# Three float32r products in place of each float32 product of the expert layer

## The chip, the cores and the metric

The program runs on all 8 cores of one Trainium2 chip. Each core takes half of the queries of one of four sequences (two cores share a sequence). The metric is the device time of the slowest core in microseconds. The engines of a core are TensorE (PE, matrix products; PEld is its weight loads), VectorE (DVE), ScalarE (ACT), GpSimd (POOL) and SyncE (SP, which issues most DMAs). Each engine has its own queue and works it off in order; they meet at semaphores.

## The reference

Two transformer layers of the form `x = x + layernorm(f(layernorm(x)))`, four sublayers in all, x of 4 x 1024 tokens by 256:

- causal attention of 16 heads with 16 dimensions each,
- a mixture of 16 experts for the first 256 tokens: `silu(x @ gate) * (x @ up) @ down`, 176 hidden features per expert, 4 experts per token,
- causal attention with a linear position bias,
- a linear layer with binarised weights.

All of it is in float32. The change lies in the second sublayer.

## The kernel before

The kernel is written per engine: each stage has one function for each of `sync`, `scalar`, `vector`, `gpsimd` and `tensor`, and an engine's program is these functions one after the other. Their order inside is written out by hand.

The expert stage (`experts`, from line 1320) takes all 256 tokens at once. The 16 x 176 hidden features are cut into 22 chunks of 128 features, counted by f. For chunk f:

- SP loads two pieces of weights, `w_in[f]` (gate and up, 128x512, 256 KB) and `w_down[f]` (128x256, 128 KB), into one of 11 slots (lines 1345 to 1347). The chunks 0 to 3 are loaded during attention, 4 to 10 when attention is over, then come 32 small DMAs of position rows for layer 1 (line 613), then the chunks from 11 on, each when the chunk 11 before it has been used.
- PE makes gate and up (line 1486): for each of the two, two float32 products of 128x128 by 128x256, added up in PSUM. The trace shows a float32 product as two records (two passes). A bfloat16 product (line 1493) spreads each token's share of the expert over the features.
- ACT takes silu of the gate (line 1386).
- DVE multiplies it by up (line 1433, the gate product) and by the share (line 1439, the share product).
- PE adds the chunk's part of the down product to the sums (line 1504), two float32 products, two chunks later (`LAG`).

Between these steps other work is placed by chunk number: the reciprocal of the softmax denominators of attention's second half (DVE, chunk 2, line 1212), POOL's store of them to DRAM (line 1219), their broadcast load (line 1224) and the scaling of the heads (line 1231); the output projection of that half (PE, chunk 6, line 1286; it waits for the scaling) with its moments (DVE, chunk 7) and additions (chunks 9 and 10); the moments, norms and transposes for layer 1 and a copy of binary weights (chunks 11 to 14); and layer 1's projections of queries and keys for the second half of the tokens (chunks 15 to 20). These last use ACT and DVE in turn: ACT rounds a product to float32r (`round`), DVE takes the rest (`lower`), PE selects the head pairs from both (`select`, line 900), and ACT and DVE copy the results (`leave`) into `kT` and `qT`. The second half of the tokens goes to the upper halves of the columns of `kT` and `qT1`; the lower halves are written after the expert stage.

float32r is a float32 number cut to fewer bits, which PE multiplies in a single pass; an engine that writes a tile of that type rounds.

Of the kernel before, what the change touches and what calls it, by code (L numbers as in the profile page):

```python
# [11 lines left out]

# [294 lines left out]
def sandwich(nc, io, out):  # L307
    with ExitStack() as ctx:
# [68 lines left out]
        sb("beside_qT1", [P, NG * PAIRS * C // 4])  # L377
# [942 lines left out]
def experts(nc, sem, io, t, out0, project1):  # L1320
# [8 lines left out]
    xT = normT[:, 0, 0:DC * tokens].rearrange("p (c t) -> p c t", c=DC)  # L1329
# [9 lines left out]
     hidden_done, act_done, down_done, binary_turned, binaryT_done, sums_left, x_done) = (sem("e_" + name) for name in (  # L1339
         "owners_loaded", "norm_done", "transposed", "normT_done", "share_turned", "shareT_done", "in_made",  # L1340
         "share_made", "gate_done", "hidden_done", "act_done", "down_done", "binary_turned", "binaryT_done",
         "sums_left", "x_done"))
    t.update(sums_left=sums_left)

# [18 lines left out]
    def sync(sp):  # L1363
        sp.wait_ge(out0.prob_used, out0.blocks)
        for f in range(FIRST_IN_FLIGHT, slots):
            load(sp, f)
        t["position_rows"](sp)
        for f in range(slots, chunks):
            sp.wait_ge(in_made, f - slots + 1)
            sp.wait_ge(down_done, f - slots + 1)  # L1370
            load(sp, f)
# [9 lines left out]
    def scalar(act):  # L1381
        for f in range(chunks):
            act.wait_ge(in_made, f + 1)
# [9 lines left out]
            if 0 <= f - AT_SELECT < HALF - 1:  # L1393
                project1.round(act, f - AT_SELECT + 1)

    def vector(dve):
# [13 lines left out]
        dve.wait_ge(transposed, 1)  # L1410
        nc.vector.tensor_copy(normT[:, 0, 0:DC * tokens], turned[:, 0:DC * tokens]).then_inc(normT_done, 1)
        for f in range(chunks):
            if f == AT_INVERT:
                out0.invert(dve, 1)
# [31 lines left out]
            if f == AT_VALUES:  # L1446
                project1.take_values(dve, 0)
        dve.wait_ge(down_done, chunks)
# [12 lines left out]
    def tensor(pe):  # L1461
# [18 lines left out]
        def gate_up(f):  # L1480
            pe.wait_ge(weights_arrived[f % slots], 32 * (f // slots + 1))
            if f >= 2:
                pe.wait_ge(hidden_done, f - 1)
            for which in range(2):
                for c in range(DC):
                    last = nc.tensor.matmul(products[:, f % 2, which], w_in[f % slots][:, which, c, :], xT[:, c],  # L1486
                                            start=c == 0, stop=c == DC - 1, skip_group_check=True)
# [8 lines left out]
        def down(f):  # L1496
            pe.wait_ge(act_done, f + 1)
# [5 lines left out]
            for s in range(nt):  # L1503
                last = nc.tensor.matmul(sums[:, s], hiddenT[:, f % 3, s * P:(s + 1) * P], w_down[f % slots],  # L1504
                                        start=False, stop=f == chunks - 1, skip_group_check=True)
# [250 lines left out]
```

## Time and profile before

| | |
|---|---|
| time, median of 3 runs | 413.47 us (413.16 to 414.32) |
| profiled execution, its own time | 411.8 us |
| its span on the slowest core (core 4; all cores 405.4 to 410.0) | 410.0 us |
| busy: PE / DVE / ACT / POOL | 347.0 / 251.3 / 165.5 / 78.4 us |
| first gate product record of chunk 0 (L1486) | 185.02 us |
| share product of the last chunk, 21 (L1439) | 274.41 us |
| moments of the sums of the experts (L464) | 276.97 us |

All readings are of core 4, in microseconds from the start of its span. The profiled execution is one of many: its time is not the median, so a change is worked out against 411.8 us and then carried over to 413.47 us. A busy time counts an engine's own instructions; records of PE overlap, since products are pipelined.

### The profile page before, as it was taken

How to read it: one execution, taken by the hardware profiler on the slowest of the kernel's cores; microseconds unless marked ns; L12 is line 12 of the kernel's file. 1: busy time of each engine (PE TensorE's matmuls, PEld its weight loads, DVE VectorE, ACT ScalarE, POOL GpSimd, SP SyncE). 2: the span in 40 equal slices, each digit the busy share in tenths (PEclk: the TensorE clock that was granted, in tenths of full speed). 3: DMA queues.
4: the chain of work that ended last, by engine and by line, in shares of the span. 5: the costliest groups of instructions: out<-in, count | busy, mean ns of one | idle time of the engine just before them, and what ended most of it. 6: DMA issues, size and time to landing. Idle time of an engine off the chain costs nothing.

```text
span 410.0 us, 6762 instructions; the slowest of 8 cores (405.4 to 410.0 us)
## 1 busy us (share of the span) xinstructions
PE 347.0 (85%) x2725; PEld 201.1 (49%) x2725; DVE 251.3 (61%) x439; ACT 165.5 (40%) x227; POOL 78.4 (19%) x150
## 2 busy tenths in 40 slices
PE   0599957999899899989979999998977599999834
PEld 0355534544334343436767776586643344544533
DVE  1755697888898993063316723436369488882563
ACT  1163412566666668871101132213320357668112
POOL 4648160041101024221130200001000000000064
PEclk9999995999999999999989999998896599999968
DMA  6251000010000602008653400000020000000001
GB/s 185 62 148 53 2 2 2 4 31 16 18 2 19 180 10 64 15 1 232 159 200 117 115 0 2 0 2 0 0 53 0 3 3 2 3 4 2 0 2 51
DMA packets 14909, 18.09 MB, mean 44 GB/s; under 512 B 4269, under 2 KB 10221, under 8 KB 14878
## 3 DMA queue, kind: packets, MB, share of 16 engines
q1 hardware_dynamic: 13214, 15.48, 13.5%
q0 software_dynamic: 1664, 2.17, 2.2%
q8 instruction: 22, 0.36, 0.4%
q14 instruction: 9, 0.07, 0.1%
HBM read 15.22 MB, written 0.66 MB: 39 GB/s over the span
## 4 chain that ended last, share of the span: by engine, by line
PE 66%; DVE 13%; ACT 7%; DMA 5%; issue 4%; POOL 3%; SPq 1%; POOLq 0%; DVEq 0%; ACTq 0%
PE psum L1080 11%; DVE tops L1124 8%; PE psum L1486 7%; PE psum L1067 7%; PE psum L1023 7%; PE psum L883 7%; ACT prob L1101 6%; PE psum L1046 5%; PE psum L900 4%; PE psum L927 4%; PE psum L1504 4%; PE psum L1286 3%; DMA x<-in_x 2%; DMA inverses<-den 2%; DMA qT<-topT 1%
## 5 line engine op out<-in xcount | busy, mean ns | idle before, releaser
L1101 ACT ACTIVATE prob<-psum 128x1024 f32<-128x1024 f32 (+3 forms) x128 | 110.3, 892 | 91.9 <-PE psum L1067 90.8
L1124 DVE TENSOR_REDUCE tops<-psum 128x2 f32<-128x1024 f32 (+3 forms) x120 | 132.9, 1149 | 23.5 <-PE psum L1046 23.1
L1080 PE MATMUL psum<-prob,val 128*32 128x512 f32 (+7 forms) x640 | 61.6, 465 | 0.9 <-ACT prob L1101 0.9
L1046 PE MATMUL psum<-kT,qT 64*128 64x512 f32 (+3 forms) x288 | 59.4, 439 | 3.1 <-DVE tops L1124 1.9
L1067 PE MATMUL psum<-qT,kT 64*128 64x512 f32 (+7 forms) x320 | 57.5, 399 | 2.5 <-DVE tops L1124 1.5
L480 POOL TENSOR_SCALAR shifted<-moments 128x1 f32<-128x1 f32 (+2 forms) x23 | 5.5, 238 | 189.6 <-DVE moments L467 189.1
L1023 PE MATMUL psum<-later_keys,eyes 64*128 64x256 bf16 (+2 forms) x288 | 29.4, 286 | 9.8 <-DVE tops L1124 4.9
L1023 PE MATMUL psum<-earlier_queries,eyes 64*128 64x128 bf16 (+2 forms) x384 | 28.1, 226 | 9.8 <-DMA qT<-topT 6.6
L1046 PEld LDWEIGHTS psum<-kT,qT 64*128 64x128 f32 x288 | 28.6, 204 | 15.6 <-ACT prob L1101 6.1
L1386 ACT ACTIVATE prob<-psum 128x256 f32<-128x256 f32 x22 | 8.5, 384 | 64.7 <-PE psum L1486 64.7
L1067 PEld LDWEIGHTS psum<-qT,kT 64*128 64x128 f32 x320 | 28.5, 193 | 12.4 <-DVE tops L1124 7.1
L1158 POOL DMA_DIRECT2D norm<-heads x32 | 15.9, 504 | 90.1 <-ACT heads L1110 90.0
L1023 PEld LDWEIGHTS psum<-earlier_queries,eyes 64*128 64x128 bf16 x384 | 11.3, 96 | 43.4 <-ACT prob L1101 15.0
L883 PE MATMUL psum<-normT,w_qkv 128*128 128x512 f32 (+2 forms) x80 | 30.2, 511 | 1.9 <-ACT normT L818 1.9
L1433 DVE TENSOR_TENSOR prob<-prob,psum 128x256 f32<-128x256 f32 x22 | 9.3, 421 | 32.2 <-ACT prob L1386 32.2
L1486 PE MATMUL psum<-normT,prob 128*128 128x256 f32 x112 | 26.9, 383 | 0.0
L670 DVE SCALAR_TENSOR_TENSOR parts<-psum,b_qk,parts 128x512 fp32r<-128x512 f32 (+2 forms) x20 | 11.7, 587 | 21.8 <-ACT parts L829 21.6
L464 DVE BATCH_NORM_STATS2 stats<-psum 128x6 f32<-128x256 f32 x18 | 7.1, 420 | 27.8 <-PE psum L1286 22.2
L900 PE MATMUL psum<-parts,select 64*128 64x512 f32 (+2 forms) x160 | 22.8, 379 | 1.3 <-DVE parts L670 0.5
L1486 PEld LDWEIGHTS psum<-normT,prob 128*128 128x128 f32 x112 | 20.9, 190 | 3.3 <-issue 0.5
L1080 PEld LDWEIGHTS psum<-prob,val 128*32 128x32 f32 x640 | 13.4, 108 | 17.2 <-issue 11.8
L829 ACT ACTIVATE parts<-psum,b_qk 128x512 fp32r<-128x512 f32 (+2 forms) x20 | 11.2, 560 | 26.3 <-PE psum L883 26.3
(115 smaller groups left out, 411.8 us busy)
## 6 DMA issues: line engine op xcount, KB each, us to landing
prob<-in_w_in SPq DMA_DIRECT2D x14, 256.0 KB, 3.2
prob<-in_w_down SPq DMA_DIRECT2D x14, 128.0 KB, 3.8
w_qkv<-in_w_qkv SPq DMA_DIRECT2D x2, 768.0 KB, 8.2
w_qkv<-in_w_in SPq DMA_DIRECT2D x6, 256.0 KB, 4.3
x<-in_x SPq DMA_DIRECT2D x2, 512.0 KB, 6.4
norm<-heads POOLq DMA_DIRECT2D x32, 32.0 KB, 1.8
scratch<-in_w_down SPq DMA_DIRECT2D x8, 128.0 KB, 4.4
normT<-inverses POOLq DMA_DIRECT2D x4, 256.0 KB, 5.1
```

The lines of the kernel that those rows point to most:

```text
L883: last = nc.tensor.matmul(psum[:, product_bank(i), 0:width(i)].rearrange("p (s q) -> p s q", q=q), t["w_qkv"][:, layer, c, m * P:(m + 1) * ...
L900: last = nc.tensor.matmul(psum[:, bank + half, here], t["select"][halves[half], a, kind].rearrange("p h b d -> p (h b d)").bitcast(F32R), ...
L927: last = nc.tensor.matmul(values_bank(v, s), normT[:, u, c * C + s * P:c * C + (s + 1) * P], t["w_qkv"][:, layer, c, 2 * D:3 * D], start=c ...
L1023: nc.tensor.matmul(psum[:, slot_bank(s) + half, 0:per * width].rearrange("p (a c) -> p a c", a=per)[:, :, here], t["eyes"][at, part], tabl ...
L1046: last = nc.tensor.matmul(psum[:, slot_bank(s) + half, (a - a0) * keys:(a - a0 + 1) * keys], qT[halves[half], g, qc, a, j * P:(j + 1) * P] ...
L1067: last = nc.tensor.matmul(psum[:, slot_bank(s) + half, (a - a0) * (q1 - q0):(a - a0 + 1) * (q1 - q0)], kT[halves[half], g, a, kb * P:(kb + ...
L1080: last = nc.tensor.matmul(accs[h * VW:(h + 1) * VW, k % 2, q0 - qc * C:C], val[:, g, kb, h * VW:(h + 1) * VW], prob[:, v % PROBS, h // 2, ...
L1101: nc.scalar.activation(prob[:, v % PROBS, a0:a0 + per, :, 0:q1 - q0].rearrange("p a h q -> p h a q"), psum[:, slot_bank(s):slot_bank(s) + ...
L1124: nc.vector.reduce_max(tops[:, k, 0 if masked else 1, :, a0:a0 + per, j], psum[:, slot_bank(s):slot_bank(s) + 2, 0:per * keys] .rearrange( ...
L1158: pool.dma_start(t["headsT"][at:at + HD, qc, g // 2, :], heads[h * VW:h * VW + HD, heads_at[k], :])\
L1486: last = nc.tensor.matmul(products[:, f % 2, which], w_in[f % slots][:, which, c, :], xT[:, c], start=c == 0, stop=c == DC - 1, skip_group ...
L1504: last = nc.tensor.matmul(sums[:, s], hiddenT[:, f % 3, s * P:(s + 1) * P], w_down[f % slots], start=False, stop=f == chunks - 1, skip_gro ...
```

## The change

The products of the expert stage go from one float32 product to three float32r products each. For a product of w and x, both are split into a rounded part and a rest, `w = w0 + w1`, `x = x0 + x1`; PE adds up w0 x0, w0 x1 and w1 x0. The product of the two rests is left out.

- ACT rounds (copies into a float32r tile) and DVE subtracts: x once, `w_in` of chunk f+2 and `w_down` of chunk f in each chunk, and the hidden features of chunk f-1. The copy of x to `normT` on DVE is replaced by x's rounding on ACT and subtraction on DVE.
- The parts lie in the lower halves of `kT` (`in_part`, three chunks deep, and x), of `qT1` (`down_part`, three deep) and in a room beside `qT1` (`hidden_parts`, two deep).
- PE's `gate_up` waits for `in_lowered` instead of the weights, `down` for `hidden_lowered` and `down_lowered`. Their products are 12 and 6 instead of 4 and 2.
- SP waits, before it loads chunk 6, until the broadcast loads of the inverses of both halves are over (`inverse_loaded`).

```diff
-    xT = normT[:, 0, 0:DC * tokens].rearrange("p (c t) -> p c t", c=DC)
+    kT, qT = t["kT"], t["qT"][1]
+    hidden_parts = t["beside_qT1"][:].rearrange("p (b k t) -> p b k t", k=2, t=tokens)
...
+    def wide(n):
+        return kT[:, n // PAIRS, n % PAIRS, 0:2 * DC * P]
+
+    def in_part(f, part):
+        return wide(2 * (f % 3) + part)
+
+    def x_part(part):
+        return wide(2 * 3 + part)
+
+    def down_part(f, part):
+        n = 2 * (f % 3) + part
+        return qT[:, n // PAIRS, 0, n % PAIRS, 0:D]
+
+    def flat(w):
+        return w.rearrange("p w c f -> p (w c f)")
+
+    def round_in(act, f):
+        act.wait_ge(weights_arrived[f % slots], 32 * (f // slots + 1))
+        if f >= 3:
+            act.wait_ge(in_made, f - 2)
+        nc.scalar.copy(in_part(f, 0).bitcast(F32R), flat(w_in[f % slots])).then_inc(in_rounded, 1)
+
+    def lower_in(dve, f):
+        dve.wait_ge(in_rounded, f + 1)
+        nc.vector.tensor_tensor(in_part(f, 1).bitcast(F32R), flat(w_in[f % slots]), in_part(f, 0), ALU.subtract)\
+            .then_inc(in_lowered, 1)
+
+    def round_down(act, f):
+        if f >= 3:
+            act.wait_ge(down_done, f - 2)
+        nc.scalar.copy(down_part(f, 0).bitcast(F32R), w_down[f % slots]).then_inc(down_rounded, 1)
+
+    def lower_down(dve, f):
+        dve.wait_ge(down_rounded, f + 1)
+        nc.vector.tensor_tensor(down_part(f, 1).bitcast(F32R), w_down[f % slots], down_part(f, 0), ALU.subtract)\
+            .then_inc(down_lowered, 1)
+
+    def round_hidden(act, f):
+        act.wait_ge(act_done, f + 1)
+        if f >= 2:
+            act.wait_ge(down_done, f - 1)
+        nc.scalar.copy(hidden_parts[:, f % 2, 0].bitcast(F32R), hiddenT[:, f % 3]).then_inc(hidden_rounded, 1)
+
+    def lower_hidden(dve, f):
+        dve.wait_ge(hidden_rounded, f + 1)
+        nc.vector.tensor_tensor(hidden_parts[:, f % 2, 1].bitcast(F32R), hiddenT[:, f % 3], hidden_parts[:, f % 2, 0],
+                                ALU.subtract).then_inc(hidden_lowered, 1)
 
...
     def sync(sp):
         sp.wait_ge(out0.prob_used, out0.blocks)
         for f in range(FIRST_IN_FLIGHT, slots):
+            if f == FIRST_IN_FLIGHT + 2:
+                sp.wait_ge(out0.inverse_loaded, 16 * DC * 2)
             load(sp, f)
         t["position_rows"](sp)
...
     def scalar(act):
+        round_in(act, 0)
+        act.wait_ge(transposed, 1)
+        nc.scalar.copy(x_part(0).bitcast(F32R), turned[:, 0:DC * tokens]).then_inc(x_rounded, 1)
+        round_in(act, 1)
         for f in range(chunks):
+            if f:
+                round_hidden(act, f - 1)
+            if f + 2 < chunks:
+                round_in(act, f + 2)
+            round_down(act, f)
             act.wait_ge(in_made, f + 1)
...
+        round_hidden(act, chunks - 1)
...
-        dve.wait_ge(transposed, 1)
-        nc.vector.tensor_copy(normT[:, 0, 0:DC * tokens], turned[:, 0:DC * tokens]).then_inc(normT_done, 1)
+        lower_in(dve, 0)
+        dve.wait_ge(x_rounded, 1)
+        nc.vector.tensor_tensor(x_part(1).bitcast(F32R), turned[:, 0:DC * tokens], x_part(0), ALU.subtract).then_inc(normT_done, 1)
+        lower_in(dve, 1)
         for f in range(chunks):
+            if f:
+                lower_hidden(dve, f - 1)
+            if f + 2 < chunks:
+                lower_in(dve, f + 2)
+            lower_down(dve, f)
             if f == AT_INVERT:
...
+        lower_hidden(dve, chunks - 1)
...
         def gate_up(f):
-            pe.wait_ge(weights_arrived[f % slots], 32 * (f // slots + 1))
+            pe.wait_ge(in_lowered, f + 1)
             if f >= 2:
                 pe.wait_ge(hidden_done, f - 1)
             for which in range(2):
-                for c in range(DC):
-                    last = nc.tensor.matmul(products[:, f % 2, which], w_in[f % slots][:, which, c, :], xT[:, c],
-                                            start=c == 0, stop=c == DC - 1, skip_group_check=True)
+                for n, (c, w, x) in enumerate(product(range(DC), range(2), range(2))):
+                    if w and x:
+                        continue
+                    at = (which * DC + c) * P
+                    last = nc.tensor.matmul(products[:, f % 2, which], in_part(f, w)[:, at:at + P].bitcast(F32R),
+                                            x_part(x)[:, c * tokens:(c + 1) * tokens].bitcast(F32R),
+                                            start=n == 0, stop=n == 4 * DC - 2, skip_group_check=True)
             last.then_inc(in_made, 1)
...
         def down(f):
-            pe.wait_ge(act_done, f + 1)
+            pe.wait_ge(hidden_lowered, f + 1)
+            pe.wait_ge(down_lowered, f + 1)
...
             for s in range(nt):
-                last = nc.tensor.matmul(sums[:, s], hiddenT[:, f % 3, s * P:(s + 1) * P], w_down[f % slots],
-                                        start=False, stop=f == chunks - 1, skip_group_check=True)
+                for h, w in ((0, 0), (0, 1), (1, 0)):
+                    last = nc.tensor.matmul(sums[:, s], hidden_parts[:, f % 2, h, s * P:(s + 1) * P].bitcast(F32R),
+                                            down_part(f, w).bitcast(F32R), start=False, stop=f == chunks - 1 and h == 1,
+                                            skip_group_check=True)
             last.then_inc(down_done, 1)
```

## Rows read from the trace of the kernel before

**Rows 1.** the page's part 4: the chain that ended last, shares by engine

```profile
PE 66%; DVE 13%; ACT 7%; DMA 5%; issue 4%; POOL 3%; SPq 1%; POOLq 0%; DVEq 0%; ACTq 0%
```

**Rows 2.** windows: stretch, length, busy PE, PEld, DVE, ACT, POOL (instructions), PEclk, DMA, GB/s

```profile
210.60:214.10 3.50, 3.50 (x16) 3.01 (x15) 1.96 (x8) 0.00 (x0) 0.94 (x2) 0.90 0.88 310
...
214.90:237.55 22.65, 22.65 (x103) 17.48 (x103) 14.98 (x43) 2.94 (x8) 2.44 (x5) 1.00 0.36 105
```

**Rows 3.** timeline, one chunk: start, length, engine, line, operation, tiles, form, count, [idle]

```profile
195.51 0.42 DVE L1439 TENSOR_TENSOR prob<-prob,psum 128x256 f32<-128x256 f32 x1
...
195.72 1.89 PE L1486 MATMUL psum<-normT,prob 128*128 128x256 f32 x8
...
197.75 1.13 PE L1504 MATMUL psum<-scratch,prob 128*128 128x256 f32 x4
```

**Rows 4.** chain of waits in order of time: start, length, what, count

```profile
237.44 0.87 PE psum L870 x8
...
22.87 1.13 PE psum L900 x7
```

**Rows 5.** timeline: instructions of ACT and DVE like the added ones

```profile
51.04 0.41 ACT L851 ACTIVATE x_own<-w_ffn 128x256 f32<-128x256 f32 x1
51.35 0.19 ACT L851 ACTIVATION_READ_ACCUMULATOR x_own<-w_ffn 128x1 f32 x1
...
182.41 0.59 ACT L1110 COPY heads<-psum 128x512 f32<-128x512 f32 x1 [0.86 <-PE psum L1080]
183.01 1.28 ACT L1386 ACT_TABLE_LOAD   x1
...
219.88 0.75 DVE L1316 TENSOR_TENSOR x<-x,scratch 128x256 f32<-128x256 f32 x2
```

**Rows 6.** timeline: inverses of attention's first half and of its second

```profile
153.58 0.60 POOL L1219 DMA_DIRECT2D inverses<-den  x1
...
161.10 1.28 POOL L1231 TENSOR_TENSOR norm<-norm,normT 128x512 f32<-128x512 f32 x1 [4.19 <-DMA normT<-inverses]
...
190.40 0.55 DVE L1212 RECIPROCAL den<-den 128x64 f32<-128x64 f32 x1
...
191.24 0.60 POOL L1219 DMA_DIRECT2D inverses<-den  x1 [5.93 <-DVE den L1212]
```

**Rows 7.** timeline of SP: first position DMA, loads of chunks 11 and 12

```profile
192.80 0.40 SPq L614 DMA_DIRECT2D pos_k<-in_pos_k  x1
...
206.31 0.35 SPq L1346 DMA_DIRECT2D w_ffn<-in_w_in  x1
...
207.24 0.36 SPq L1346 DMA_DIRECT2D w_qkv<-in_w_in  x1
```

**Rows 8.** view of line 1347, the loads of w_down: issue to landing

```profile
DMA to landing us min/median/max: 2.5/4.1/6.6
```

**Rows 9.** timeline: share products 0, 6, 7, 14, 15, 21; moments of sums

```profile
187.92 0.42 DVE L1439 TENSOR_TENSOR prob<-prob,psum 128x256 f32<-128x256 f32 x1
...
204.51 0.42 DVE L1439 TENSOR_TENSOR prob<-prob,psum 128x256 f32<-128x256 f32 x1
...
215.64 0.42 DVE L1439 TENSOR_TENSOR prob<-prob,psum 128x256 f32<-128x256 f32 x1
...
237.08 0.42 DVE L1439 TENSOR_TENSOR prob<-prob,psum 128x256 f32<-128x256 f32 x1
...
240.95 0.42 DVE L1439 TENSOR_TENSOR prob<-prob,psum 128x256 f32<-128x256 f32 x1
...
274.41 0.42 DVE L1439 TENSOR_TENSOR prob<-prob,psum 128x256 f32<-128x256 f32 x1
...
276.97 0.76 DVE L464 BATCH_NORM_STATS2 stats<-psum 128x6 f32<-128x256 f32 x2 [2.15 <-PE psum L1504]
```

**Rows 10.** timeline of PE: the output projection's first record

```profile
207.25 0.39 PE L1267 MATMUL psum<-bias_rows,ones_b 65*128 65x512 bf16 x1 [2.38 <-POOL norm L1231]
```

**Rows 11.** windows, as rows 2: the stretch behind it

```profile
207.90:211.30 3.40, 3.40 (x9) 2.52 (x8) 0.58 (x2) 0.00 (x0) 0.00 (x0) 0.50 0.89 299
```

More of the change, by code:

```diff
@@ L11 @@
 from contextlib import ExitStack
+from itertools import product
 import numpy as np
@@ L376, in sandwich @@
         t["pos_q"] = sb("pos_q", [P, DC, PAIRS, C], BF16)
-        sb("beside_qT1", [P, NG * PAIRS * C // 4])
+        t["beside_qT1"] = sb("beside_qT1", [P, NG * PAIRS * C // 4])
         t["turned_heads"], t["weighted"] = (t[name][:].rearrange(form).rearrange("p (g t) -> p g t", t=C) for name, form in (
@@ L1338, in experts @@
     (owners_loaded, norm_done, transposed, normT_done, share_turned, shareT_done, in_made, share_made, gate_done,
-     hidden_done, act_done, down_done, binary_turned, binaryT_done, sums_left, x_done) = (sem("e_" + name) for name in (
+     hidden_done, act_done, down_done, binary_turned, binaryT_done, sums_left, x_done, x_rounded, in_rounded, in_lowered,
+     down_rounded, down_lowered, hidden_rounded, hidden_lowered) = (sem("e_" + name) for name in (
          "owners_loaded", "norm_done", "transposed", "normT_done", "share_turned", "shareT_done", "in_made",
@@ L1341, in experts @@
          "share_made", "gate_done", "hidden_done", "act_done", "down_done", "binary_turned", "binaryT_done",
-         "sums_left", "x_done"))
+         "sums_left", "x_done", "x_rounded", "in_rounded", "in_lowered", "down_rounded", "down_lowered", "hidden_rounded",
+         "hidden_lowered"))
     t.update(sums_left=sums_left)
+    def wide(n):
[4 more added lines that the diff above has]
+        return wide(2 * 3 + part)
```

## The prediction

> **What bounds the kernel now.** I read the chain of waits first: 66% of the span is TensorE (PE) [rows 1]. Then the expert stage by windows: from 214.90 to 237.55 us PE is busy for all 22.65 us, DVE for 14.98 and ACT for 2.94 [rows 2]. Then one chunk in order of time [rows 3]. The 8 records of gate and up (four float32 products, two passes each) last 1.89 us, the 4 of down 1.13. From one chunk's share product on DVE (L1439) to the next it is 3.00 us: 195.51 to 204.51 over three chunks [rows 3, 9]. So PE bounds a chunk, and ACT (one silu) and DVE (two products of 0.42 us) follow it.
>
> **The new loop.** The change shortens PE's part and gives ACT three copies and DVE three subtractions per chunk. All queues run in order, so the order inside a chunk decides. ACT: round_hidden(f-1), round_in(f+2), round_down(f), silu(f). DVE: lower_hidden(f-1), lower_in(f+2), lower_down(f), other work, gate product(f), share product(f). round_hidden(f-1) waits for share product(f-1). Each lower waits for its round. So round_in(f+2), though two chunks early for PE, stands behind a wait for the chunk just ended, and gate product(f) stands behind lower_in(f+2). That closes a loop from share product to share product which PE is not part of.
>
> Its price, with 0.04 us per hand-over between engines (an estimate from the gaps after an ACT or PE end in this stage):
> - round_hidden, 128x256 from SBUF: 0.41, but ACT's next instruction starts 0.31 after it (51.04, 51.35) [rows 5]: 0.31.
> - round_in, 128x512: 0.59 as the copy of heads [rows 5]; taken 0.60.
> - lower_in, 128x512 with two SBUF operands: no row. Two of 128x256 in a row last 0.75, the second starting 0.33 after the first [rows 5]. One of double width saves a start: 0.60 to 0.75; taken 0.65, nearer the row's streaming part.
> - lower_down 0.33, gate product 0.42, its own semaphore 0.03, share product 0.42 [rows 3, 5].
> Sum: 0.04+0.31+0.60+0.04+0.65+0.33+0.42+0.03+0.42 = **2.84 us**, bounds 2.75 to 3.0. silu(f) ends before lower_down does and isn't on it.
>
> **PE's part.** gate/up become 12 and down 6 single-pass products of 256 columns. A full 128-row weight load with a short product comes every 0.87/8 = 0.109 us [rows 4]; that is the lower price. From above: seven 64-row float32r products of 512 columns, two side by side, take 1.13 us [rows 4], so a pair 0.28 to 0.32, about 0.15 for 256 columns; a full-height one may take two passes like float32, 0.216 (1.73/8). I take 0.109, as the loads are the same. Then 18 x 0.109 = 1.96 against 12 x 0.216 = 2.59: 0.63 less per chunk, and PE's chunk is 3.00 - 0.63 = 2.37 us. That lies under the loop's 2.84, so **the loop takes PE's place** and a clean chunk gains 0.16 us, not 0.63.
>
> **What was hidden comes out.** DVE's other work (moments, adds, the copy of binary weights, normalising) stands between lower_down and gate product in chunks 7 and 9 to 14. Under PE's 3.00 us it cost nothing. In the loop it adds in full: 1.96 us in chunk 7 (window 210.60 to 214.10) and 14.98 - 16 x 0.42 = 8.26 us in chunks 9 to 14 [rows 2].
>
> **SP's new wait.** Loads of chunks 6 to 10 now wait until the inverses of the second half are loaded. These start with the reciprocal in DVE's chunk 2, POOL's store 0.84 us after it starts (190.40, 191.24), and in the quiet first half from store to multiply 7.5 us (153.58 to 161.10) [rows 6]. After the wait a load is two issues, the first 0.35 long, and lands 2.5 us or more after the second (median 4.1) [rows 7, 8]: 2.95 with the gaps. ACT wants chunk 6 in its chunk 4. The 32 position DMAs, which follow load 10 on SP, take 206.31 - 192.80 = 13.5 us and five loads 5 x 0.93 [rows 7], so load 11 is late too. PE's own wait for the scaled heads (2.38 us, then 3.4 us at a granted clock of 0.50, the 1.2 GHz level) [rows 10, 11] goes, as chunk 6 comes after the inverses.
>
> **Start.** ACT makes four copies of 512 and one of 256 columns ahead of the first silu: 4 x 0.59 + 0.41 - 4 x 0.10 = 2.4 us from 183.0, some 0.7 waiting for the transposes of x (estimate), then the table load of 1.28 that used to stand at 183.01 in idle time [rows 5]. 183.0+2.4+0.7+1.28 = 187.4, silu and gate product: share product(0) starts at 188.3 instead of 187.92 [rows 9].
> The Trainium skill (ScalarE: Activation LUTs, What ACT_TABLE_LOAD costs) speaks against moving it: besides the 1283 ns load it counts a drain of about 1380 ns. No run here has an instruction close enough behind a load to show that. By it the sum would be 1.4 us more.
>
> **The sum, by starts of the share product (L1439), before in brackets [rows 9].**
> - Chunk 3: 188.3 + 3 x 2.84 + 0.55 (reciprocal) = 197.4 [195.51].
> - Reciprocal's end in chunk 2: 188.3 + 2.84 + 0.42 + 1.97 (loop up to lower_down) + 0.55 = 194.1. Inverses: + 0.3 + 7.5 = 201.9. Chunk 6's weights: + 3.0 = 204.9. ACT would have been ready at 197.4 + 0.42 + 0.35 = 198.2: **6.7 us of standstill**.
> - Chunk 4: 204.9 + 2.07 (rest of the loop) = 207.0; chunk 6: 212.6 [204.51].
> - Chunk 7: + 2.84 + 1.96 + 0.4 (PE's two projections end late) = 217.8 [215.64]. The old kernel spent 11.1 us between these two, so most of the lag goes here.
> - Chunk 8: 220.7. Load 11: 201.9 + 4.65 + 13.5 + 2.95 = 223.0; ACT is ready at 221.5: 1.5 more.
> - Chunk 14: 223.0 + 2.07 + 5 x 2.84 + 8.26 = 247.5 [237.08]; chunk 15: 250.4 [240.95].
> - Chunks 16 to 21 carry layer 1's projections and selections, 5 to 6 us of PE each: there PE, with the hand-overs of leave and round, bounds again. 33.46 - 6 x 0.63 = 29.7: chunk 21 at 280.1 [274.41].
> - End: share product 0.42, round_hidden, lower_hidden, six products 0.66, PE's drain 0.27 and hand-overs: 2.3, so 282.4 [276.97].
> **+5.4 us.** The rest of the program is unchanged and moves along. The profiled execution took 411.8 us (span 410.0): 417.2; on the median of 413.47: **418.9 us**.
>
> At nothing: the regions taken (first halves of kT, qT1 and the room beside it) are not written until after this stage, and no instruction waits for them; the copies' waits for a free part (in_made, down_done) are met a chunk earlier, since PE then waits for the loop. If PE is late they cost PE's chunk, 2.37.
>
> **Rivals.**
> - *The other side: PE stays the bound*, ACT and DVE really running two chunks ahead. For it: ACT is idle for most of the stage. Price: 22 x 0.63 = 13.9 and PE's wait of 2.4 saved, about 3.7 of standstill for chunk 6's weights: 400.9. It decides when the loop is under 2.37 us; against it is the order in the code. 0.06.
> - *The late loads don't hold ACT up* (chunk 6 lands by 198.2, 6.7 us sooner): 418.9 - 6.7 - 1.5 = 410.7. Against: 7.5 us in a quiet stretch. 0.08.
> - *The same loop, smaller by its bounds*, and more gained in chunks 16 to 21: near 413.5. 0.08.
> - *PE's clock falls* to 0.50 in the thinned chunks, as after the 2.4 us gap [rows 10, 11]: PE's chunk is then 18 x 0.218 + 0.5 = 4.4 us, 1.6 above the loop in the six clean chunks: 428.5. Against: gaps of a clean chunk are 0.5 us. 0.08.
> - *The change does not do what it says*: a full-height float32r product costs 0.216 like one pass of float32. From 0.138 on (18 x 0.138 + 0.41 = 2.9) PE binds; at 0.216 a chunk is 4.3: 22 x 1.28 less the wait of 4.5 that is hidden: 437. 0.04.
> - The forecast: 0.66, own range 415 to 424.
>
> Within 0.3% (412.2 to 414.7) is what a measurement can't tell from no change. Slower: 0.66 + 0.08 + 0.04 = 0.78; the same 0.08; faster 0.14. The range of 413 to 427 leaves out the two fast cases and the far ends of the slow ones.
>
> **What would show it.** Right: ACT's idle time ahead of round_hidden ended by DVE's share product; DVE never idle long between lower_in and gate product; share products 2.8 us apart in clean chunks; PE idle inside chunks, waiting for DVE; one gap of 6 us or more ended by a weight DMA in chunk 4. Wrong: PE without gaps at 2.4 us per chunk, float32r products over 0.14 us apart, or chunk 6's weights there in time.

## The result and the profile after

The changed kernel takes 425.7 us (median of 4 runs, 421.6 to 444.5) beside 413.3 us of the kernel before on the same chip: ratio 1.026, 95% interval 1.020 to 1.031. The forecast was 418.9 us, range 413 to 427. In the run of 444.5 us, and in five of the thirteen runs of the kernel before with filling products (further below), four cores had a mean granted clock of 0.78 to 0.89, so the medians from here on leave these out (424.7 us for the changed kernel, 11.4 us above the kernel before), while the ratios leave out more, every run that lies 1.5% or more above the fastest of its kernel.

The profiled execution took 426.7 us. Its slowest core is core 7, not core 4. First its chain that ended last, shares by engine:

```profile
PE 55%; DVE 17%; ACT 10%; SPq 5%; DMA 5%; issue 4%; POOL 2%; POOLq 0%; ACTq 0%; DVEq 0%
```

PE had 66% [rows 1]. DVE, ACT and now SP's queue have taken over a part of the path. What they took shows in the timeline of one clean chunk on core 4 (start, length, engine, line, operation, tiles, form, count, idle time before and its releaser):

```profile
218.33 0.42 DVE L1510 TENSOR_TENSOR prob<-prob,psum 128x256 f32<-128x256 f32 x1
...
218.78 0.41 ACT L1390 CAST beside_qT<-prob 128x256 fp32r<-128x256 f32 x1 [0.94 <-DVE prob L1510]
219.10 0.61 ACT L1369 CAST kT<-prob 128x512 fp32r<-128x512 f32 x1
219.22 0.42 DVE L1394 TENSOR_TENSOR beside_qT<-prob,beside_qT 128x256 fp32r<-128x256 f32 x1 [0.47 <-ACT beside_qT L1390]
219.62 0.40 ACT L1379 CAST qT<-prob 128x256 fp32r<-128x256 f32 x1
219.74 0.69 DVE L1373 TENSOR_TENSOR kT<-prob,kT 128x512 fp32r<-128x512 f32 x1
...
220.35 0.42 DVE L1383 TENSOR_TENSOR qT<-prob,qT 128x256 fp32r<-128x256 f32 x1
220.69 0.41 DVE L1504 TENSOR_TENSOR prob<-prob,psum 128x256 f32<-128x256 f32 x1
...
221.14 0.42 DVE L1510 TENSOR_TENSOR prob<-prob,psum 128x256 f32<-128x256 f32 x1
```

Follow it from share product (L1510) to share product: round_hidden 0.03 after its end, round_in 0.32 later, lower_in 0.03 after round_in's end, then lower_down, gate product and share product at intervals of 0.61, 0.34 and 0.45. That is the whole 2.81 us, with no PE instruction on it. In [rows 3, 9] the chunk was 3.00 us and PE filled it.

The two standstills, core 4, from the same view:

```profile
201.51 0.33 SPq L1398 DMA_DIRECT2D prob<-in_w_in  x1
...
204.80 0.62 ACT L1369 CAST kT<-prob 128x512 fp32r<-128x512 f32 x1 [6.27 <-DMA prob<-in_w_down]
...
221.01 0.35 SPq L1398 DMA_DIRECT2D w_ffn<-in_w_in  x1
...
224.01 0.62 ACT L1369 CAST kT<-w_ffn 128x512 fp32r<-128x512 f32 x1 [2.02 <-DMA scratch<-in_w_down]
```

The first is chunk 6's weights, which SP may issue only at 201.51; the second is load 11, issued behind 32 position DMAs. Share products 0, 6, 14, 15, 21 and the first moments behind the stage (the counterparts of [rows 9]; line 1439 is now 1510):

```profile
188.84 0.42 DVE L1510 TENSOR_TENSOR prob<-prob,psum 128x256 f32<-128x256 f32 x1
...
212.45 0.42 DVE L1510 TENSOR_TENSOR prob<-prob,psum 128x256 f32<-128x256 f32 x1
...
248.19 0.42 DVE L1510 TENSOR_TENSOR prob<-prob,psum 128x256 f32<-128x256 f32 x1
...
251.00 0.42 DVE L1510 TENSOR_TENSOR prob<-prob,psum 128x256 f32<-128x256 f32 x1
...
280.38 0.42 DVE L1510 TENSOR_TENSOR prob<-prob,psum 128x256 f32<-128x256 f32 x1
...
282.76 0.43 DVE L465 BATCH_NORM_STATS2 stats<-psum 128x6 f32<-128x256 f32 x1 [1.07 <-PE psum L1582]
```

So core 4, on which the forecast was worked out, ends its stage 5.8 us later than before (276.97); 5.4 were forecast. The kernel lost 11.4 us, twice that. The other cores show why. The table has, in us, the interval of two share products in which the cores differ most, the end of the stage (those first moments), and the time from there to ACT's last table load, where layer 1's attention begins.

| core | before: 6 to 7 | stage end | behind it | after: 8 to 9 | stage end | behind it |
|---|---|---|---|---|---|---|
| 0 | 8.6 | 273.1 | 25.2 | 7.2 | 283.2 | 22.1 |
| 1 | 10.8 | 278.1 | 25.1 | 8.4 | 282.8 | 25.2 |
| 2 | 8.6 | 272.9 | 25.2 | 6.6 | 281.4 | 26.6 |
| 3 | 7.5 | 274.5 | 25.2 | 9.9 | 286.8 | 26.5 |
| 4 | 11.1 | 277.0 | 25.2 | 6.5 | 282.8 | 26.6 |
| 5 | 11.3 | 277.9 | 25.1 | 10.5 | 284.8 | 22.1 |
| 6 | 10.8 | 276.9 | 22.2 | 6.8 | 283.6 | 22.1 |
| 7 | 7.9 | 272.7 | 25.2 | 9.4 | 284.2 | 33.7 |

The stage ends 8.3 us later in the mean (4.8 to 12.3). And the same work behind it takes 22 to 34 us, longest where PE's granted clock is low longest. Core 7 there, by windows (columns as [rows 2]):

```profile
285.80:289.20 3.40, 2.37 (x25) 1.64 (x22) 2.84 (x8) 1.61 (x4) 0.49 (x1) 1.00 0.00 0
289.20:316.50 27.30, 26.62 (x108) 17.48 (x106) 7.95 (x20) 5.26 (x12) 0.93 (x2) 0.50 0.09 20
```

The granted clock falls to 0.50 (the 1.2 GHz level) at 289.2, right behind a stretch in which PE had 1 us of gaps, and stays there for 27.3 us; on other cores it is 0, 6.8 or 10.2 us.

### The profile page after: what moved, and what is told of

Same layout as the page of the kernel before. It is cut to its first block, busy times and chain, and to the rows that moved or that the text cites. A ratio compares the mean times of both kernels' runs of the same rounds, so it can differ in the third digit from the quotient of the medians.

```text
span 424.7 us, 7219 instructions; the slowest of 8 cores (412.4 to 424.7 us)
## 1 busy us (share of the span) xinstructions
PE 349.6 (82%) x2857; PEld 209.5 (49%) x2857; DVE 280.6 (66%) x505; ACT 191.3 (45%) x294; POOL 78.1 (18%) x150
## 4 chain that ended last, share of the span: by engine, by line
PE 55%; DVE 17%; ACT 10%; SPq 5%; DMA 5%; issue 4%; POOL 2%; POOLq 0%; ACTq 0%; DVEq 0%
PE psum L1081 11%; DVE tops L1125 8%; PE psum L884 7%; PE psum L1068 7%; PE psum L1024 6%; ACT prob L1102 6%; PE psum L1047 5%; PE psum L901 5%; PE psum L928 4%; DMA x<-in_x 2%; SPq L615 2%; PE psum L1561 2%; PE psum L1287 2%; SPq L617 2%; ACT kT L1369 2%
## 5 line engine op out<-in xcount | busy, mean ns | idle before, releaser
L1125 DVE TENSOR_REDUCE tops<-psum 128x2 f32<-128x1024 f32 (+3 forms) x120 | 132.9, 1149 | 23.9 <-PE psum L1047 23.5
L1561 PE MATMUL psum<-kT 128*128 128x256 f32 x264 | 38.9, 300 | 14.1 <-DVE prob L1504 12.7
L1561 PEld LDWEIGHTS psum<-kT 128*128 128x128 f32 x264 | 35.3, 202 | 16.2 <-issue 7.7
L1024 PE MATMUL psum<-later_keys,eyes 64*128 64x256 bf16 (+2 forms) x288 | 29.3, 284 | 9.8 <-DVE tops L1125 4.9
L884 PE MATMUL psum<-normT,w_qkv 128*128 128x512 f32 (+2 forms) x80 | 33.5, 561 | 2.8 <-ACT normT L819 2.8
L1068 PEld LDWEIGHTS psum<-qT,kT 64*128 64x128 f32 x320 | 28.5, 193 | 12.3 <-DVE tops L1125 7.1
L1024 PEld LDWEIGHTS psum<-earlier_queries,eyes 64*128 64x128 bf16 x384 | 11.3, 96 | 43.4 <-ACT prob L1102 15.1
L901 PE MATMUL psum<-parts,select 64*128 64x512 f32 (+2 forms) x160 | 24.9, 410 | 2.1 <-DVE parts L671 1.2
L830 ACT ACTIVATE parts<-psum,b_qk 128x512 fp32r<-128x512 f32 (+2 forms) x20 | 11.2, 560 | 28.9 <-PE psum L884 28.9
L1390 ACT CAST beside_qT<-prob 128x256 fp32r<-128x256 f32 x22 | 8.9, 406 | 32.3 <-DVE prob L1510 28.1
L1582 PE MATMUL psum<-qT,beside_qT 128*128 128x256 f32 x132 | 23.0, 312 | 0.0
L884 PEld LDWEIGHTS psum<-normT,w_qkv 128*128 128x128 f32 x80 | 16.0, 233 | 13.8 <-issue 10.3
L901 PEld LDWEIGHTS psum<-parts,select 64*128 64x128 f32 x160 | 14.8, 217 | 14.9 <-issue 10.7
```

Source lines behind the costliest of these rows:

```text
L884: last = nc.tensor.matmul(psum[:, product_bank(i), 0:width(i)].rearrange("p (s q) -> p s q", q=q), t["w_qkv"][:, layer, c, m * P:(m + 1) * ...
L901: last = nc.tensor.matmul(psum[:, bank + half, here], t["select"][halves[half], a, kind].rearrange("p h b d -> p (h b d)").bitcast(F32R), ...
L1024: nc.tensor.matmul(psum[:, slot_bank(s) + half, 0:per * width].rearrange("p (a c) -> p a c", a=per)[:, :, here], t["eyes"][at, part], tabl ...
L1068: last = nc.tensor.matmul(psum[:, slot_bank(s) + half, (a - a0) * (q1 - q0):(a - a0 + 1) * (q1 - q0)], kT[halves[half], g, a, kb * P:(kb + ...
L1125: nc.vector.reduce_max(tops[:, k, 0 if masked else 1, :, a0:a0 + per, j], psum[:, slot_bank(s):slot_bank(s) + 2, 0:per * keys] .rearrange( ...
L1561: last = nc.tensor.matmul(products[:, f % 2, which], in_part(f, w)[:, at:at + P].bitcast(F32R), x_part(x)[:, c * tokens:(c + 1) * tokens]. ...
```

## The experiments

All runs in one table. "Stage end" is the mean over the cores of the profiled execution (range), "behind it" the range over the cores, as above. The runs come from several chips, and each ratio is to the kernel before on the same chip (its medians there are 413.1 to 415.9 us), so medians of different rows differ by the chip too.

| kernel | us, median (range) | ratio to before (95%) | stage end | behind it |
|---|---|---|---|---|
| before | 413.3 (413.0 to 414.3) | | 275.4 (272.7 to 278.1) | 22.2 to 25.2 |
| after | 424.7 (421.6 to 426.7) | 1.026 (1.020 to 1.031) | 283.7 (281.4 to 286.8) | 22.1 to 33.7 |
| order | 418.5 (415.5 to 421.0) | 1.011 (1.001 to 1.021) | 276.8 (274.9 to 280.0) | 22.1 to 33.7 |
| no wait | 422.4 (421.6 to 423.6) | 1.022 (1.013 to 1.031) | 281.0 (279.5 to 282.5) | 25.2 to 33.7 |
| one product | 421.7 (419.6 to 423.9) | 1.020 (1.011 to 1.030) | 282.6 (275.1 to 289.3) | 22.1 to 26.4 |
| rows first | 418.0 (416.4 to 419.2) | 1.011 (1.000 to 1.021) | 282.6 (280.7 to 285.0) | 22.1 to 25.3 |
| early inverse | 417.6 (412.5 to 422.3) | 1.003 (0.998 to 1.007) | 278.4 (276.3 to 281.2) | 22.1 to 26.6 |
| fill | 418.1 (417.0 to 418.8) | 1.009 (1.005 to 1.013) | 283.0 (279.8 to 286.2) | 22.2 |
| order, early | 413.7 (406.7 to 416.2) | none | 273.4 (270.9 to 275.7) | 22.1 to 33.7 |
| order, early, fill | 407.1 (405.1 to 407.6) | 0.978 (0.971 to 0.985) | 271.3 (268.5 to 274.1) | 22.2 |
| before, fill | 409.9 (408.1 to 411.4) | 0.992 (0.988 to 0.996) | 274.6 (273.4 to 276.9) | 22.2 |
| five edits | 402.0 (401.2 to 402.2) | 0.973 (0.967 to 0.978) | 268.6 (266.9 to 269.9) | 22.2 |
| five, POOL | 401.6 (401.1 to 403.1) | 0.973 (0.966 to 0.980) | 268.1 (265.9 to 269.9) | 22.2 |
| five, load 6 | 401.0 (400.3 to 402.2) | 0.971 (0.966 to 0.975) | 268.3 (265.9 to 269.9) | 22.2 |

### Is it the loop? Less work for PE, and another order

One product in place of three, on PE alone (ACT and DVE still make the rests, and PE still waits for them):

```diff
-                    if w and x:
+                    if w or x:
                         continue
...
-                for h, w in ((0, 0), (0, 1), (1, 0)):
+                for h, w in ((0, 0),):
```

> PE makes only the product of the two rounded parts: 4 of the 12 products of gate and up and 2 of the 6 of down; the lower parts are still made by DVE and waited for. The output lacks what the other products add. Loop theory: chunks 1 to 14 keep their starts (share product of chunk 14 at 248 us on core 4, clean chunks 2.8 us), although PE does 12 x 0.11 = 1.3 us less in each; only chunks 15 to 21, where PE binds, get shorter, by 4 to 8 us: 418 to 421. PE theory: 1.3 us less in every chunk, limited by nothing else before 20 us are gone: 405 or less.

Measured: 421.7 us. Share products 0 and 14 of core 4 and, behind them, windows:

```profile
187.72 0.42 DVE L1510 TENSOR_TENSOR prob<-prob,psum 128x256 f32<-128x256 f32 x1
...
246.89 0.42 DVE L1510 TENSOR_TENSOR prob<-prob,psum 128x256 f32<-128x256 f32 x1
```

```profile
186.70:210.60 23.90, 13.62 (x42) 9.35 (x42) 12.70 (x29) 9.05 (x25) 4.31 (x5) 0.50 0.46 130
210.60:220.80 10.20, 7.68 (x41) 5.70 (x40) 8.34 (x23) 4.17 (x12) 1.84 (x4) 1.00 0.30 54
220.80:244.70 23.90, 12.94 (x46) 9.80 (x46) 18.44 (x50) 8.05 (x21) 2.21 (x4) 0.50 0.55 180
```

PE has a third of the products, its clock falls to 0.50 for two stretches of 23.9 us, and the chunks take no notice: share products 0 to 14 span 59.2 us (187.7 to 246.9) beside 59.4 (188.8 to 248.2). PE is not in the loop. Chunks 14 to 21, where PE binds, won nothing on core 4 (35.0 us for 32.2): its clock was at 0.50 for 13.6 us of them. On the other cores they took 29.3 to 35.0.

The order, ACT (and DVE likewise, its three subtractions behind share product(f)):

```diff
         for f in range(chunks):
-            if f:
-                round_hidden(act, f - 1)
-            if f + 2 < chunks:
-                round_in(act, f + 2)
-            round_down(act, f)
             act.wait_ge(in_made, f + 1)
...
             nc.scalar.activation(gated[:, f % 2], products[:, f % 2, 0], ACT.Silu).then_inc(gate_done, 1)
+            if f:
+                round_hidden(act, f - 1)
+            ...
```

> One thing is changed against the changed kernel: ACT's three roundings of an iteration are issued behind silu(f), and DVE's three subtractions behind share product(f), in the same order among themselves. Nothing is added or left out. Loop theory (the order on ACT and DVE closes the loop of 2.8 us): the loop opens, clean chunks fall to PE's 2.4 us, chunks 7 to 14 are bound by DVE (8 x 2.15 + 8.3 = 25.5 us in place of 31), the standstill for chunk 6's weights falls one chunk later and holds fewer instructions up; the first moments behind the stage start near 273 us on core 4 (282.8 before this edit), and the kernel takes about 415.5 us (411 to 419). Rival (PE's products or the late weights set the time, and the order of the queues is indifferent): 425 us as before, clean chunks 2.8 us.

Seen around the circle, nothing changes its place; each rounding and subtraction belongs to a chunk one older, so round_hidden no longer waits for the share product that has just ended. Measured: 418.5 us. A clean chunk of core 4:

```profile
195.68 0.42 DVE L1505 TENSOR_TENSOR prob<-prob,psum 128x256 f32<-128x256 f32 x1
195.73 1.59 PE L1561 MATMUL psum<-kT 128*128 128x256 f32 x12
...
197.63 0.40 ACT L1390 CAST beside_qT<-prob 128x256 fp32r<-128x256 f32 x1
...
198.22 0.42 DVE L1505 TENSOR_TENSOR prob<-prob,psum 128x256 f32<-128x256 f32 x1
198.27 0.40 PE L1561 MATMUL psum<-kT 128*128 128x256 f32 x2
```

2.54 us, and now PE's products follow on one another: 0.12 us from start to start, and three intervals of 0.21 to 0.22 around the bfloat16 product. round_hidden (L1390) shows no wait. The stage ends 6.9 us earlier in the mean. On core 4 it was 277.3 where I expected 273: chunks 14 to 21 got longer by 1.4 (33.6 for 32.2), and the load 11 stall stayed (5.3 us from chunk 9 to 10, 3.6 without it). The standstill for chunk 6's weights came one chunk later, as expected (8.6 us from chunk 4 to 5).

### The standstills: one wait, or one late reciprocal?

```diff
-            if f == FIRST_IN_FLIGHT + 2:
-                sp.wait_ge(out0.inverse_loaded, 16 * DC * 2)
```

> One thing is changed against the changed kernel: SP's wait for the second half's inverses ahead of the load of chunk 6 is gone. Theory A (the standstill in chunk 4 is the price of that wait, and load 11 is late through it): the gap of 9 us between the share products of chunks 3 and 4 falls to 2.8, load 11 is in time, and the kernel loses 6.5 + 1.5 to 5 us: about 417. Theory B (the inverses come as late as they come, and only the instruction that waits for them changes): the gap at chunk 4 goes as well, but PE waits for the scaled heads in chunk 6 as in the kernel before (there 16.8 us from the reciprocal to the products, so until some 210 us here), the share product of chunk 7 starts at 218 as now, and only the lateness of load 11 is won: 421 to 424.

422.4 us: theory B. Share products 3 to 6 are 2.8 us apart, but PE then stands before the projection (core 4, with the scaling of the heads that it waits for):

```profile
205.31 2.66 POOL L1232 TENSOR_TENSOR norm<-norm,normT 128x512 f32<-128x512 f32 x2 [4.81 <-DMA normT<-inverses]
...
208.03 0.61 PE L1268 MATMUL psum<-bias_rows,ones_b 65*128 65x512 bf16 x1 [6.13 <-POOL norm L1232]
```

6.13 us in place of 2.38 [rows 10]; share product 7 comes at 217.4, and 218.3 with the wait. SP's wait chooses who waits for the inverses. It does a second thing, which neither theory named: with it the scaling starts 7.6 us behind the start of the reciprocal (194.01 to 201.57), without it 12.8 (192.53 to 205.31), with the loads of chunks 6 to 10 issued just ahead and 30 of the 32 position DMAs in between.

```diff
+                t["position_rows"](sp)
                 sp.wait_ge(out0.inverse_loaded, 16 * DC * 2)
             load(sp, f)
-        t["position_rows"](sp)
```

> One thing is changed against the changed kernel: SP issues its 32 position loads ahead of its wait for the inverses (behind the load of chunk 5) and not behind load 10. Theory (load 11 is late because 13.5 us of position issues stand between the wait and it): load 11 is issued as soon as its slot is free, the share products of chunks 8 and 9 are 4 to 5 us apart on every core where they are 6.5 to 10.5 now, and the kernel takes 1.5 to 5 us less, 421 to 424; the standstill in chunk 4 stays. Rival (the gap at chunk 9 is DVE's own work, additions and moments, or the transfers themselves are slow): 425, gaps as now.

Chunks 8 and 9 are 4.4 us apart on every core (6.5 to 10.5 after): load 11's lateness is the position issues alone. But in front of the wait they made the inverses late: on core 3 the scaling starts 10.0 us behind the start of the reciprocal, 7.8 in the changed kernel. Core 3, chunk 6's weights and load 11:

```profile
208.88 0.62 ACT L1369 CAST kT<-prob 128x512 fp32r<-128x512 f32 x1 [9.53 <-DMA prob<-in_w_down]
...
226.16 0.62 ACT L1369 CAST kT<-w_ffn 128x512 fp32r<-128x512 f32 x1
```

205.4 was the first of these in the changed kernel. The stage gained 1.1 us in the mean. Most of the 6.7 us of the time is therefore not what I expected the edit for: none of the cores of its profiled execution had the long half-clock stretch (22.1 to 25.3 us behind the stage).

```diff
         lower_in(dve, 1)
+        out0.invert(dve, 1)
         for f in range(chunks):
...
-            if f == AT_INVERT:
-                out0.invert(dve, 1)
```

> One thing is changed against the changed kernel: DVE makes the reciprocal of the second half ahead of its first chunk (about 187 us, when the denominators have landed) and not in chunk 2 (193.5). The orders on ACT and DVE, and SP's wait, stay. Theory (the two standstills of the changed kernel, chunk 4's for the weights of chunk 6 and chunk 9's for load 11, and PE's wait for the scaled heads, are one chain that starts at this reciprocal): inverses near 195 in place of 201.5, chunk 6's weights near 198.5, the share products of chunks 3 to 6 all 2.8 us apart, of chunks 8 and 9 4.4 us; on core 4 the first moments behind the stage at 274 (282.8 now), and the kernel about 416.5 us (413 to 419). Rival (the chain is slow because of the transfers beside it, not because it starts late): the loads of chunks 4 and 5 are then right beside the store, the inverses come at 198 or later, and half or more of the standstill stays: 420 to 424.

The chain does start at the reciprocal; core 4, reciprocal, scaling of the heads, load 11's issue:

```profile
186.15 0.55 DVE L1213 RECIPROCAL den<-den 128x64 f32<-128x64 f32 x1 [0.33 <-DMA den<-denominators]
...
195.43 2.71 POOL L1232 TENSOR_TENSOR norm<-norm,normT 128x512 f32<-128x512 f32 x2 [3.43 <-DMA normT<-inverses]
...
214.49 0.35 SPq L1398 DMA_DIRECT2D w_ffn<-in_w_in  x1
```

Inverses at 195.4, as expected, and the stage ends 5.3 us earlier in the mean. Share products 3 to 6 are 2.8 us apart on core 4, but on the others the three intervals take 8.5 to 11.2 us, since ACT still waits up to 2.6 us for chunk 6's weights. Wrong was that load 11 would be in time: the positions start 6 us earlier, but so does ACT's need. Chunks 8 and 9 stay 6.0 us apart on core 4 and 10.8 on core 3, where the weights are issued at 217.9. A position issue takes 0.43 to 0.45 us on the even cores and 0.49 to 0.51 on the odd ones; that is 2.3 us of the difference of 4.8. Most of the rest is a later start of the position issues on core 3 (1.1) and a longer landing of the weights (0.9).

### Is the rest the clock?

```diff
+    def fill():
+        nc.tensor.matmul(psum[:, 6, 0:2 * P], t["w_qkv"][:, 1, 0, 0:P], normT[:, 0, 0:2 * P], start=True, stop=True, ...)
...
                 for a in range(PAIRS):
+                    if layer and i == HALF + 2:
+                        fill()
                     select(pe, i - 1, a)
```

> Added to the changed kernel: two float32 products of 256 columns on PE (0.43 us each) whose result nothing reads, placed in the two idle gaps of 0.5 us that PE has in layer 1's projections right behind the expert stage (in the wait for DVE's lower part of the third projection, and in the wait for the row copy ahead of its second selection). Theory (these two gaps are why the granted clock of some cores falls to 0.50 right there, for 7, 10 or 27 us, and by which core it hits hardest the slowest core is made): no half-clock stretch begins between 284 and 292 us on any core, the time from the first moments behind the stage to the last table load is 22 to 22.6 us on all of them (22.1 to 33.7 in the changed kernel), the spread of the cores comes from the standstills alone, and the kernel takes about 417.5 us (415 to 420). Rival (the clock falls for another reason, or the gaps only look like the cause): half-clock stretches as before, 422 to 427, plus 0.2 us for the products.

Measured: 418.1 us, and 22.2 us behind the stage on all eight cores. The two gaps on core 7, first in the changed kernel, then filled:

```profile
287.77 0.50 PE L901 MATMUL psum<-parts,select 64*128 64x256 f32 x4 [0.52 <-DVE parts L671]
...
288.99 0.65 PE L901 MATMUL psum<-parts,select 64*128 64x256 f32 x4 [0.51 <-DVE qT L692]
```

```profile
285.94 0.60 PE L934 MATMUL psum<-normT,w_qkv 128*128 128x256 f32 x2
286.62 0.50 PE L901 MATMUL psum<-parts,select 64*128 64x256 f32 x4
...
287.27 0.70 PE L934 MATMUL psum<-normT,w_qkv 128*128 128x256 f32 x2
287.90 0.51 PE L901 MATMUL psum<-parts,select 64*128 64x256 f32 x4
```

```profile
283.10:305.30 22.20, 21.30 (x152) 14.39 (x150) 12.54 (x34) 8.23 (x18) 1.87 (x4) 1.00 0.09 19
```

The filling products are the records of L934. In the last row (windows, core 7, filled) the clock is 1.00 throughout. The cores' spans, 412.4 to 424.7 in the changed kernel, are 409.2 to 415.3. The gaps alone don't make the clock fall: cores 0, 5 and 6 of the changed kernel have the same two, and none of them leaves 1.00 in this stretch.

> The kernel before with the two filling products (float32, 256 columns, result not read) in the same two idle gaps of layer 1's projections as in the run of the changed kernel with them, and nothing else. Theory (the kernel before draws the same lot with its clock there): the time from the first moments behind the stage to the last table load is 22.2 us on all cores (25.1 on seven of them before), the kernel takes about 410 us (408 to 412), and the price of the change, both sides with the filling products, is 418.1 - 410 = 8 us. Rival (only the changed kernel's stage leaves the clock in a bad phase): 413 as before, and the change costs 5.

The same diff in the kernel before: 409.9 us, 22.2 us on all cores. It drew the same lot; in its profiled execution with stretches of 6.8 us. It seems to draw the long ones too: of its 45 runs under 420 us beside the experiments, 21 took 414.8 to 419.1 us, and in each of these one or two cores, the slowest among them, had a mean clock of 0.919 or 0.923, as core 2 of the order run has (0.919) with its stretch of 27.3 us. In the other 24 no core is under 0.934, and they took 410.7 to 413.8. No trace of such a run of the kernel before was kept, so this is read from clocks and spans alone. Without the clock the change costs 418.1 - 409.9 = 8.2 us by the medians, 7.1 by the two ratios (1.0089 / 0.9917, on 410), 8.4 by the stage ends; the other 3 to 4 us of the measured 11.4 are the longer half-clock stretch of whichever core had the worst (the last is worked out, not measured by itself, and depends on which stretches the runs of both kernels happened to draw).

### Put together

> Both edits together against the changed kernel: roundings behind silu(f) and subtractions behind share product(f), and the reciprocal ahead of the first chunk. Theory (with the loop open and the weights in time nothing is left in chunks 0 to 6 but PE, and DVE binds in 7 to 14): clean chunks of 2.5 us, share product of chunk 6 at 203.5 and of chunk 10 at 219.6 us on core 4, the first moments behind the stage at 269 (277.0 in the kernel before), the kernel about 407 us (403 to 411), faster than before. Rival (the two do not add, since PE's own late heads or the late transfers take the place of the standstill): 412 or more.

413.7 us: the stage ends at 271.7 on core 4 (269 expected), load 11 is late here too, and cores 0 and 4 drew the 27 us stretch; without the fill the runs spread from 406.7 to 416.2.

> The two edits of order and reciprocal, and the two filling products of layer 1's projections as well. Theory: the cores' stage ends as with the two edits alone (269 to 271 us), and the time behind it is 22.2 + 107 us on every core, so the slowest core is no longer the one with the long half-clock stretch: about 402 us (399 to 405), and 3 to 7 us below the two edits alone. Rival (the filling products do not touch the clock): as the two edits alone.

407.1: the lot is out (22.2 us everywhere), the stage ends at 268.5 to 274.1, later than I expected by load 11 (3.6 to 8.9 us from chunk 9 to 10).

```diff
         for f in range(slots, chunks):
+            if f == slots + 3:
+                t["position_rows"](sp)
```

> Against the kernel with order, early reciprocal and filling products (407.1 us) two edits more: SP issues the 32 position loads behind load 13 and not behind load 10, and in chunks 15 to 20 ACT's and DVE's own work for layer 1 comes ahead of the roundings and subtractions. Theory: the share products of chunks 9 and 10 are 3.6 us apart on every core (3.6 to 8.9 there), as load 11 no longer stands behind 13.5 us of position issues; chunks 14 to 21 take 32.2 us as in the changed kernel (33.6 there); the first moments behind the stage start at 266 to 269 us on all cores (268.5 to 274.1 there), the kernel takes about 401 us (398 to 404). Rival (the gap at chunk 10 is the transfers themselves, or the position rows now come too late for chunk 16): 406 or more.

402.0 us: chunks 9 and 10 are 3.6 us apart on all cores. The other edit, layer 1's work ahead of the roundings, won 0.4 us: chunks 14 to 21 take 33.2 us on core 4, not 32.2; chunk 15 loses 1.0 of the 1.3 that the later ones win.

> As the run with five edits (order, early reciprocal, filling products, position loads behind load 13, layer 1's own work first), and from chunk 7 on the subtraction of w_down's parts is done by POOL, which is idle there, and not by DVE. Theory (DVE binds chunks 7 to 14 of the reordered kernel, at 3.3 to 3.7 us a chunk where PE needs 2.55): 0.33 to 0.42 us less in each of these eight chunks, 2.5 to 3.3 us in all, the kernel at about 398.5 us (396 to 401). Rival (POOL's product is slower than a chunk, or DVE's instructions get longer beside it): no gain or a loss against the run with five edits.

401.6 us, the rival: POOL's subtraction takes 0.72 to 1.26 us (mean 0.91) where DVE's takes 0.42. On core 4 chunks 8 to 14 win 0.9 us in all (3.3 for 3.6 and 16.2 for 16.8), and chunks 14 to 21 give back 0.3; the 0.4 us of the medians lie within the ranges.

```diff
-            if f == FIRST_IN_FLIGHT + 2:
+            if f == FIRST_IN_FLIGHT + 3:
```

> Against the run with five edits (401.95 us) one more: SP issues chunk 6's weights too ahead of its wait for the inverses, so that only chunks 7 to 10 wait. Theory (what is left between chunks 3 and 6 there, 2 to 3 us in ACT's wait for chunk 6's weights, is the time from the inverses to the landing of that load): share products of chunks 3 and 6 are 7.6 to 8 us apart on all cores (7.6 to 10.7 there), the inverses come at most 0.5 us later, the kernel takes about 400 us (398.5 to 401.5). Rival (one load more beside the store and the copies of the inverses makes these late, and chunk 7's weights and PE's scaled heads with them): 402 or more.

401.0 us. Chunks 3 to 6 take 7.8 to 9.1 us (8.4 to 10.8 without the edit). Both theories have a part: ACT now waits for chunk 7's weights (2.19 us on core 0), and from the reciprocal's end to the scaling it is 10.8 us on core 4, 9.3 without the edit. It is the fastest version, at 0.971 of the kernel before; against the run with five edits the 1 us is at the edge of what the ranges can tell apart, and the two ran on different chips.

## Why the prediction was right, and where it was too small

The direction and the wide range held; the size, +5.4 us, was under half of the measured 11.4. The time lies above the forecast's own range (415 to 424) and near the end of the wide one, and neither of the two things that put it there stood in the sum, so that part is luck. On core 4 the sum came within 0.7 us at every share product that it names. Point by point:

- **Start**: share product 0 forecast at 188.3, measured 188.84. On seven cores silu starts 0.01 us behind the end of the table load and the load 0.02 us behind the copy before it, so the 1.4 us that the prediction names for a drain did not come. On core 4 silu waited 1.10 us, for PE. Core 7:

```profile
185.16 0.41 ACT L1379 CAST qT<-scratch 128x256 fp32r<-128x256 f32 x1
185.58 1.28 ACT L1449 ACT_TABLE_LOAD   x1
186.88 0.39 ACT L1449 ACTIVATE prob<-psum 128x256 f32<-128x256 f32 x1
```

- **The loop**: 2.84 forecast, 2.81 measured, its pieces within 0.04. The two runs above show that it, and not PE, sets the chunk. Right, but for chunk 7 (below).
- **PE's chunk**: 2.37 forecast, 2.54 measured once PE binds: a float32r product takes 0.12 us, not 0.109. The upper price (0.216) is out. It changed nothing while the loop bound.
- **DVE's hidden work comes out**: chunk 9 to 14 took 20.6 us on core 4 for five chunks; 5 x 2.81 is 14.1, so 6.5 us of moments and additions stand in the path. With the 1.6 us of chunk 9 (4.38 less 2.81) it is 8.1, and 8.26 were forecast. Right.
- **Chunk 7**: 5.2 us forecast, 5.88 measured. In the run with the early reciprocal it is 4.53 on every core, so PE's two projections end 1.35 us late and not 0.4. On core 4 the granted clock was 0.50 from 205.5 to 212.3, behind the standstill.
- **SP's new wait**: 6.7 us of standstill forecast, 6.27 measured. That the wait is not the cause but only the place was the part that the prediction did not say: without it PE waits 6.1 us at the projection.
- **Chunks 15 to 21**: 29.7 forecast from 250.4 to 280.1, measured 29.4 (251.0 to 280.4). Right.
- **Load 11**: 1.5 us forecast, the step that was mis-sized. Its 13.5 us of position issues came from core 4 [rows 7]. On the odd cores they take 15.4 to 15.8 us from first to last. With 4.4 us as the interval without a stall, it is 2.1 to 2.9 us on the even cores and 4.0 to 6.1 on the odd ones.
- **Core 4 as the measure**: the step that failed. I took the core that was slowest before and carried its shift over. But it had one of the larger losses to give back [rows 10, 11]: 11.1 us between share products 6 and 7, where four other cores had 7.5 to 8.6. Those could save little, and lost 8.5 to 12.3 us instead of 5.8.
- **"The rest of the program is unchanged and moves along"**: also failed. The instructions are the same, but what moves along includes the clock. I gave PE's clock a chance (0.08) inside the thinned chunks; on core 4 it is 0.50 from 205.5 to 212.3, where the share products stay 2.8 us apart, and 1.00 from there to the end of the stage. Behind the stage, where PE binds, it costs 0.42 us for each us at 0.50: (33.66 - 22.15) / 27.3.

The Trainium skill (TensorE: Matmul & The Clock Gate, A second HAM failure mode: psum-queue depth-cycling) tells of a bfloat16 kernel in which PE's frequent short idle times between groups of products, as it cycles through the banks of PSUM, make its clock swing. The two gaps of 0.5 us and the runs with the fill (22.2 us on all cores in place of 22.1 to 33.7) agree, though the products here are others, and that section would have put this on the list of rivals.

What stays open: why the half-clock stretch is 6.8 us on one core, 27.3 on another and absent on a third with the same gaps. That removing the two gaps removes it on all cores is shown; what decides whether it comes and how long it lasts is not.

## What to carry to other kernels

When a product is split over three engines, draw the order of each queue around one chunk and ask which instruction waits for the chunk that has just ended: one index (round_hidden of f - 1 ahead of, not behind, silu of f) was worth 0.27 us a chunk. When a wait is added, follow the data it waits for to its start; here an instruction moved by 8 us at the head of the chain did what taking the wait out could not. On several cores, work the sum out for each core before naming the slowest, and look behind the changed stage for short gaps of PE.

## What the runs showed of the hardware

- The same position DMAs are issued every 0.44 to 0.45 us on the even cores and every 0.50 to 0.51 us on the odd ones (from first to last, over 31); before it was 0.41 to 0.43 and 0.49 to 0.52. In all fourteen kernels the odd cores are slower (0.46 to 0.52 against 0.41 to 0.46).
- With a third of its products, PE at a granted clock of 0.50 for 48 of 58 us cost the loop, which it is no part of, nothing (core 4, 59.2 us for 59.4).
- Two unread products, whose records last 0.60 and 0.70 us, in gaps that were idle anyway, made all cores run the 22 us behind the stage at full clock; the times of the kernel with order and early reciprocal spread over 9.5 us without them (406.7 to 416.2, 4 runs) and 2.5 with them (405.1 to 407.6, 4 runs).
- A table load on ACT takes 1.28 us; on seven cores of the changed kernel the next instruction starts 0.01 us behind its end.
- POOL subtracts 128x256 into float32r in 0.72 to 1.26 us, DVE in 0.42 (0.34 from start to start).
